# Split probabilities in two buffers, the last tile's transposes ahead of the value product before it, and the second router's inputs and logits made another way

### What does this kernel compute?

```python
x = x + L0_xattn(layernorm(x), ctx)   # 16 heads of 64, two key segments, LoRA
x = x + L0_ffn(layernorm(x))          # router, 8 experts of 1024 and a shared one
x = x + L1_xattn(layernorm(x), ctx)   # 8 heads of 32, 77 keys
x = x + L1_ffn(layernorm(x))          # 8 experts of 256:
#   logits = x2 @ router_w; probs = softmax(logits); top_p, top_e = top_k(probs, 2)
#   y = (gelu(xd @ w_in[e] + b_in[e]) @ w_out[e] + b_out[e]) * p; x2 += both choices' y
```

### Which lines change?

The split probabilities `ph` and `pl` get two buffers by the tile's parity, and ScalarE waits for the value product two tiles back. In the last step but one of the pipeline (t = 15) the transposes of tile 15 are issued before the value product of tile 14 instead of after it. The order of VectorE's step stays: add product 14 to x, statistics, low parts of tile 15.

In the second attention the normalised tiles for the router come from GpSimd (0 to 9 between its steps, 10 to 13 after the last), and the ScalarE and VectorE instructions for them are gone. In the last block the logits of tiles 10 to 15 are made straight with the tile stationary and the 8 router columns moving, 36 matmuls, tile group by tile group; the 12 wide matmuls, two copies and six transposes back are gone. VectorE takes the maximum of these logits before it chooses for tiles 0 to 9, and TensorE's counting matmuls move from behind expert 0's first product to behind expert 1's.

The diff (unchanged lines, and the declarations of semaphores and tiles, are cut):

```diff
@@ -823,7 +823,7 @@
...
     mx, su, inv = sb("mx", [P, H, NS]), sb("su", [P, H, NS]), sb("inv", [P, H, NS])
-    ph, pl = sb("ph", [P, CH, P], FR), sb("pl", [P, CH, P], FR)
+    ph, pl = sb("ph", [P, 2, CH, P], FR), sb("pl", [P, 2, CH, P], FR)
     ps_x = pb("ps_x", [P, 512])
...
@@ -915,16 +915,18 @@
...
                     transpose_x(t + 2, q)
+                if static and t == NT - 1:
+                    transpose_probs(t, q)
                 if not static or t >= 1:
...
                                 wait(pe, s_plo, 2 * t + i - 1)
-                        last = product(nc, ps_o[:, 0:D], (ph[:, ch, :], pl[:, ch, :]),
+                        last = product(nc, ps_o[:, 0:D], (ph[:, 1 - q, ch, :], pl[:, 1 - q, ch, :]),
                                        (Bh[:, b_o, ch, :], Bl[:, b_o, ch, :]), ch == 0, ch == CH - 1)
                     last.then_inc(s_o, 1)
-                if not static or 0 <= t < NT:
+                if not static or 0 <= t < NT - 1:
                     transpose_probs(t, q)
...
@@ -986,10 +988,10 @@
...
 
-        def low_probs(t):
+        def low_probs(t, q):
             for i, cs in enumerate(parts):
                 wait(dve, s_phi, 2 * t + i + 1)
-                nc.vector.tensor_tensor(pl[:, cs], probs_t[:, cs], ph[:, cs], ALU.subtract).then_inc(s_plo, 1)
+                nc.vector.tensor_tensor(pl[:, q, cs], probs_t[:, cs], ph[:, q, cs], ALU.subtract).then_inc(s_plo, 1)
 
...
@@ -1051,7 +1053,7 @@
...
             if not static or 0 <= t < NT:
-                low_probs(t)
+                low_probs(t, q)
             if static and ahead and t in ahead.AGGREGATED:
...
@@ -1073,12 +1075,9 @@
...
         total(1, 1)
-        low_probs(0)
+        low_probs(0, 0)
         if ahead:
-            steps(dve, step, [(1, 3), (3, 7), (7, 9), (9, 11), (11, 13), (13, 15)])
-            dve.wait_ge(s_aggr, 14)
-            ahead.later(dve)
-            steps(dve, step, [(15, NT + 1)])
+            steps(dve, step, [(1, 3), (3, 7), (7, 9), (9, 11), (11, 13), (13, 15), (15, NT + 1)])
             dve.wait_ge(s_bn, NT)
...
@@ -1106,11 +1105,11 @@
...
 
-        def high_probs(t):
+        def high_probs(t, q):
             wait(act, s_pt, t + 1)
-            wait(act, s_o, t)
+            wait(act, s_o, t - 1)
             for cs in parts:
-                nc.scalar.copy(ph[:, cs], probs_t[:, cs]).then_inc(s_phi, 1)
+                nc.scalar.copy(ph[:, q, cs], probs_t[:, cs]).then_inc(s_phi, 1)
 
...
@@ -1150,18 +1149,11 @@
...
             if not static or 0 <= t < NT:
-                high_probs(t)
+                high_probs(t, q)
 
         exponentials(1, 1)
-        high_probs(0)
-        if not ahead:
-            steps(act, step, [(1, 3), (3, NT - 3), (NT - 3, NT - 1), (NT - 1, NT + 1)])
-            return
-        steps(act, step, [(1, 3), (3, 11)])
-        for t in range(11, NT - 1):
-            step(t, t % 2)
-            ahead.normalise(act, *ahead.NORMALISED[t])
-        steps(act, step, [(NT - 1, NT + 1)])
+        high_probs(0, 0)
+        steps(act, step, [(1, 3), (3, NT - 3), (NT - 3, NT - 1), (NT - 1, NT + 1)])
 
...
@@ -1371,63 +1363,48 @@
...
 
-    NORMALISED = {11: (0, 3), 12: (3, 5), 13: (5, 7), 14: (7, 10)}
-
-    def normalise(self, act, t0, t1):
-
-        act.wait_ge(self.s_shift, 1 if t1 <= 8 else 2)
-        for t in range(t0, t1):
-            self.nc.scalar.activation(self.rows(t), self.g.X[:, t, :], ACT.Identity, bias=self.shift[:, t, :],
-                                      scale=self.g.rstd[:, t:t + 1]).then_inc(self.s_xn, 1)
-
-    def later(self, dve):
-
-        self.deviation.make(dve, 2)
-        self.normalise_later(range(Last.RT, NT - 2), self.s_later)
-
-    def normalise_later(self, tiles, made):
+    def normalise(self, eng, on, tiles, made):
 
         for t in tiles:
-            self.nc.vector.tensor_scalar(self.rows(t), self.g.X[:, t, :], self.g.mv[:, t, 0:1], self.g.rstd[:, t:t + 1],
+            on.tensor_scalar(self.rows(t), self.g.X[:, t, :], self.g.mv[:, t, 0:1], self.g.rstd[:, t:t + 1],
                              ALU.subtract, ALU.mult).then_inc(made, 1)
...
         self.deviation.make(dve, 3)
-        self.normalise_later(range(NT - 2, NT), self.s_later)
+        self.normalise(dve, v, range(NT - 2, NT), self.s_xn_last)
         dve.wait_ge(self.s_lg, 2)
...
         self.chain.link(dve, v.tensor_tensor(b.sh, self.ps_l, b.mx.to_broadcast([P, b.n, E]), ALU.subtract))
-        dve.wait_ge(self.s_later, NT - Last.RT)
-
-    def shifts(self, pool, t0, t1, made, done):
-
-        gp, shift = self.nc.gpsimd, self.shift[:, t0:t1, 0]
-        gp.tensor_tensor(shift, self.g.mv[:, t0:t1, 0], self.g.rstd[:, t0:t1], ALU.mult).then_inc(made, 1)
-        pool.wait_ge(made, done + 1)
-        gp.tensor_scalar(shift, shift, -1.0, None, ALU.mult).then_inc(self.s_shift, 1)
+        dve.wait_ge(self.s_xn_last, 2)
 
...
 
-        d, made = self.deviation, self.s_dev
+        gp, d, made, xn = self.nc.gpsimd, self.deviation, self.s_dev, self.s_xn
         pool.wait_ge(s_aggr, 8)
...
         d.end_on_gpsimd(pool, 0, made, d.BEGIN)
-        self.shifts(pool, 0, 8, made, d.LINKS)
+        self.normalise(pool, gp, range(0, 3), xn)
         probs(11, 1)
+        self.normalise(pool, gp, range(3, 7), xn)
         probs(12, 0)
+        self.normalise(pool, gp, range(7, 8), xn)
         pool.wait_ge(s_aggr, 10)
-        d.begin_on_gpsimd(pool, 1, made, d.LINKS + 1)
+        d.begin_on_gpsimd(pool, 1, made, d.LINKS)
         probs(13, 1)
-        d.end_on_gpsimd(pool, 1, made, d.LINKS + 1 + d.BEGIN)
-        self.shifts(pool, 8, Last.RT, made, 2 * d.LINKS + 1)
+        d.end_on_gpsimd(pool, 1, made, d.LINKS + d.BEGIN)
+        self.normalise(pool, gp, range(8, Last.RT), xn)
         probs(14, 0)
...
         probs(15, 1)
+        pool.wait_ge(s_aggr, 14)
+        d.on_gpsimd(pool, 2, made, 2 * d.LINKS)
+        self.normalise(pool, gp, range(Last.RT, NT - 2), xn)
+        pool.wait_ge(xn, NT - 2)
 
...
@@ -1683,18 +1658,23 @@
...
                     for i, (ts, ps, _, _) in enumerate(parts):
-                        pe.wait_ge(ahead.s_later, NT - RT)
+                        if i == 2:
+                            pe.wait_ge(ahead.s_xn_last, 2)
+                        else:
+                            pe.wait_ge(ahead.s_xn, NT - 2)
                         for k in range(DK):
...
                     pe.wait_ge(s_rl, 1)
-                    pe.wait_ge(s_xl, 3)
-                    for h, l, ps in ((xh, xl, ps_lt[:, 0, :]), (bh, bl, ps_lt[:, 1, 0:REST * P])):
-                        for k in range(DK):
-                            last = product(nc, ps, (rh[:, k, :], rl[:, k, :]), (h[:, k, :], l[:, k, :]), k == 0, k == DK - 1)
-                        last.then_inc(s_lt, 1)
+                    for i, (ts, _, h, l) in enumerate(parts):
+                        pe.wait_ge(s_xl, i + 1)
+                        for t in range(ts.start, ts.stop):
+                            cs = slice((t - ts.start) * P, (t - ts.start + 1) * P)
+                            for k in range(DK):
+                                last = product(nc, ps_l[:, t - RT, :], (h[:, k, cs], l[:, k, cs]), (rh[:, k, :], rl[:, k, :]), k == 0, k == DK - 1)
+                    last.then_inc(s_lg, 1)
                     for r in range(E + 1):
...
@@ -1706,11 +1686,7 @@
...
                                 last.then_inc(s_m1, 1)
-                        if r == 0:
-                            pe.wait_ge(s_lc, 2)
-                            for t in range(DT):
-                                last = nc.tensor.transpose(ps_l[:, t, :], lt[:, t, :], g.ident[0:E, 0:E])
-                            last.then_inc(s_lg, 1)
+                        if r == 1:
                             pe.wait_ge(s_sh, 1)
...
@@ -1799,8 +1775,6 @@
...
                                 pe.wait_ge(b_h, AHEAD)
-                            if n == 1:
-                                pe.wait_ge(s_bias_x, 1)
                             wait(pe, r_xl, n - 1)
...
@@ -1859,9 +1833,6 @@
...
                         a_.copy(h, ps).then_inc(s_xh, 1)
-                    for i, (t0, t1) in enumerate(((REST, DT), (0, REST))):
-                        act.wait_ge(s_lt, i + 1)
-                        a_.copy(lt[:, t0:t1, :].rearrange("p t d -> p (t d)"), ps_lt[:, i, 0:(t1 - t0) * P]).then_inc(s_lc, 1)
                     self.high_w1(act, 1)
...
@@ -1939,11 +1910,11 @@
...
                         v.tensor_tensor(l, ps, h, ALU.subtract).then_inc(s_xl, 1)
-                    top_two(nc, g, dve, self.chain, c)
-                    v.tensor_tensor(c.both, c.is1, c.is2, ALU.add).then_inc(s_both, 1)
                     dve.wait_ge(s_lg, 1)
...
                     v.tensor_tensor(b.sh[:], ps_l, b.mx[:].to_broadcast([P, DT, E]), ALU.subtract).then_inc(s_sh, 1)
+                    top_two(nc, g, dve, self.chain, c)
+                    v.tensor_tensor(c.both, c.is1, c.is2, ALU.add).then_inc(s_both, 1)
 
...
```

(10 more changed lines are left out.)

### Where does the old version spend its time?

The page is one execution under the profiler, slowest core; times in us unless marked ns, Lnnn a source line. Parts: engine busy times, 40 slices in busy tenths (PEclk is TensorE's granted clock), DMA queues, the critical chain, the costliest instruction groups (busy, mean ns, idle before and its releaser), DMA issues. The chain is left out here.

```text
span 856.6 us, 17265 instructions
## 1 busy us (share of the span) xinstructions
PE 786.8 (92%) x5871; PEld 735.2 (86%) x5871; DVE 624.6 (73%) x1286; ACT 455.0 (53%) x989; POOL 262.4 (31%) x309
## 2 busy tenths in 40 slices
PE   8898999996979999999999999888899879989974
PEld 6887999996579999999999999866789868969874
DVE  3789999996684447878888875776788758756655
ACT  2643333323555566777777755642556636626652
POOL 4313323231015620233323533240324306433440
PEclk9999999998999999999999999996999979999998
DMA  8991000001303258666777758922010003633325
GB/s 234 332 272 39 2 0 1 1 1 24 136 21 140 92 169 308 231 216 215 214 230 245 234 141 279 324 31 99 1 50 2 2 13 113 226 118 111 112 95 177
DMA packets 59555, 112.44 MB, mean 131 GB/s; under 512 B 8610, under 2 KB 46596, under 8 KB 52964
## 3 DMA queue, kind: packets, MB, share of 16 engines
q1 hardware_dynamic: 47908, 94.00, 33.5%
q0 software_dynamic: 9408, 15.53, 7.5%
q10 hardware_dynamic: 2176, 2.10, 0.8%
HBM read 82.91 MB, written 28.70 MB: 130 GB/s over the span
## 5 line engine op out<-in xcount | busy, mean ns | idle before, releaser
L2473 POOL DMA_INDIRECT accumulated<-m_yo,m_token x39 | 77.6, 1989 | 187.2 <-ACT m_yo L2628 152.9
L143 PE MATMUL e_ps_o<-e_w2h,e_hh 128*128 128x256 f32 x440 | 122.6, 279 | 4.4 <-DVE e_hl L2674 4.3
L145 PE MATMUL e_ps_o<-e_w2h,e_hl 128*128 128x256 f32 x440 | 121.8, 277 | 0.0
L144 PE MATMUL e_ps_o<-e_w2l,e_hh 128*128 128x256 f32 x440 | 121.7, 277 | 0.0
L2608 ACT ACTIVATE e_hf<-e_ps_h,e_b1s 128x256 f32<-128x256 f32 (+1 forms) x248 | 98.0, 446 | 41.8 <-PE e_ps_h L145 28.9
L143 PE MATMUL e_ps_h<-e_xh,e_w1h 128*128 128x256 f32 x384 | 110.8, 288 | 5.6 <-issue 5.6
L1171 POOL TENSOR_TENSOR at_pr<-at_pr,at_inv 128x1168 f32<-128x1168 f32 (+2 forms) x48 | 58.8, 1238 | 173.4 <-DVE at_inv L987 173.4
L144 PE MATMUL e_ps_h<-e_xl,e_w1h 128*128 128x256 f32 x384 | 108.4, 282 | 0.0
L145 PE MATMUL e_ps_h<-e_xh,e_w1l 128*128 128x256 f32 x384 | 108.2, 282 | 0.0
L143 PEld LDWEIGHTS e_ps_o<-e_w2h,e_hh 128*128 128x128 f32 x440 | 82.6, 188 | 5.3 <-DVE e_hl L2674 5.3
L2674 DVE TENSOR_TENSOR e_hl<-e_hf,e_hh 128x512 fp32r<-128x512 f32 (+1 forms) x124 | 71.4, 625 | 18.8 <-ACT e_hh L2614 18.8
(11 more groups left out here) (443 smaller groups left out, 2223.9 us busy)
## 6 DMA issues: line engine op xcount, KB each, us to landing
e_w1s<-in_m_w SPq DMA_DIRECT2D x24, 1024.0 KB, 4.9
e_w2s<-in_m_w SPq DMA_DIRECT2D x24, 1024.0 KB, 7.3
slots_in<-zero SPq DMA_DIRECT2D x20, 258.0 KB, 8.9
e_xin<-slots_in SPq DMA_DIRECT2D x16, 258.0 KB, 4.8
last_slots_in<-zero SPq DMA_DIRECT2D x14, 258.0 KB, 8.7
d_xin<-last_slots_in SPq DMA_DIRECT2D x10, 258.0 KB, 2.8
d_results<-last_results SPq DMA_DIRECT2D x10, 256.0 KB, 5.4
as_wk<-in_a_wk SPq DMA_DIRECT2D x4, 512.0 KB, 8.9
```

Of the source, the lines that this page charges most:

```text
L143: nc.tensor.matmul(out, lh, rh, start=start, stop=False)
L144: nc.tensor.matmul(out, lh, rl, start=False, stop=False)
L145: return nc.tensor.matmul(out, ll, rh, start=False, stop=stop)
L2473: nc.gpsimd.indirect_dma_start(out=g.acc, out_offset=bass.IndirectOffsetOnAxis(ap=token[:, n, a:a + 1], axis=0), in_=yo[:, q, a, :], in_of ...
```

### What were the times without the change?

| what | value |
|---|---|
| time, median of 3 runs (lowest, highest) | 857.92 us (855.84, 860.13) |
| the profiled execution's own time, and its span | 858.36 us, 856.6 us |
| mean granted TensorE clock | 0.965 |
| busy share: TensorE / weight load / VectorE / ScalarE / GpSimd | 92% / 86% / 73% / 53% / 31% |
| first attention's last step, TensorE idle from 194.06 us | until 196.38 us |
| VectorE in a step: adding the product to x, statistics | 0.42 us, 0.43 us |
| second attention's last value product | 684.87 to 686.9 us |
| the last block's first instruction | 692.17 us |
| TensorE clock 692.0 to 700.3, 700.3 to 704.0, 704 to 711 us | 0.50, 1.00, 0.76 |
| VectorE, choosing two experts for tiles 0 to 9 | 696.27 to 700.54 us |

### What was expected?

TensorE was taken as the limit in the steady steps, where the second buffer frees nothing; 2.3 + 1.3 - 2.2 + 2, given as about 3.2 us over 857.9, made 861.0 us, 8 times in 10 between 856.5 and 865.5.

### Faster or slower?

Change in run time: +1.5%.

| | before | changed |
|---|---|---|
| time, median (lowest, highest) | 859.02 us (855.84, 863.46) | 873.52 us (870.57, 874.37) |
| ratio to the kernel before | | 1.0149, 95% interval 1.0114 to 1.0185 |
| the profiled execution's span | 856.6 us | 872.1 us |
| mean granted TensorE clock | 0.965 | 0.955 |
| GpSimd busy | 262.4 us | 279.8 us |

The change costs 1.49%, which on 859.0 us is 12.8 us (9.8 to 15.9). The forecast was 861.0, with a range that ended at 865.5.

A forecast was written before the change was run, and what follows sets the result against it.

The forecast's parts named there:

- The first attention's end: Last steps of the first attention: TensorE waits for GpSimd's probabilities of tile 15, product 15 starts later; +2.3 us, +1.3 for clock.
- 2.3 + 1.3: First attention: 2.3 us for product 15 starting near 205.0 instead of 202.74, 1.3 us for a possibly halved clock.
- The second attention's end: End of second attention: GpSimd has the normalised tiles earlier than ScalarE, VectorE loses 3.9 us of work; last product 2.2 us earlier.
- The last block: Final block: choosing for tiles 0 to 9 and counting come later, GpSimd's slots 2 to 4 us after 709.05; +2 us.
- the narrow logits cost about what the wide ones did: Last block: the new logits' matmuls take about as long as the old ones and start earlier; no separate term.
- The path: Last block: later slots, scatters and slot loads reach TensorE, whose wait was 0.38 already with little slack; +2 us.
- The four terms: Whole kernel: 2.3 and 1.3 at first attention's end, -2.2 at second's, +2 in last block; given as about 3.2 us.
- end on the other side: Whole kernel not slower, about 856.5 us, if the clock stays up and the scatters' DMA waits absorb the later slots.

### Why was the prediction wrong?

**Main cause of the outcome.** The kernel became 1.49% slower (1.14% to 1.85%) through three separate losses, none of which is the whole. Each was put on the old kernel alone: the transposes of the last tile issued ahead of the previous tile's value product, with two buffers, cost 0.81% (0.45 to 1.17), the router's tiles on GpSimd 0.53% (0.22 to 0.83), the narrow logits and the later count in the last block 0.40% (0.11 to 0.69). The first is the largest by its middle value, but the intervals overlap.

What is sharp is the core of each in the traces of nine kernels. From the first attention's first value product to the next stage took 128.3 to 128.4 us in all four kernels with the old order and 131.7 to 132.0 in all five with the new one. From VectorE's last add of a product to the last block's start took 5.2 us in three kernels that give GpSimd nothing more to do there and 9.3 to 9.7 in four with all of them. From the last block's start to the end took 163.5 to 167.4 us in five kernels with the old block and 169.8 to 174.4 in three with the new one; the means differ by 5.6 us. An estimate from these rows, 3.6 + 4.1 + 5.6 = 13.3 us, is near the measured 12.8.

**The first attention's end was called right: 3.6 us.** I had said that TensorE would wait for GpSimd's probabilities (it waited 4.20 us), that VectorE, by its program's order, splits tile 15 only after it has added product 14, and that the clock would fall. The terms were 2.3 + 1.3, the traces show +3.6, and the granted clock of the 3.7 us behind the wait is 0.54. The Trainium skill, "TensorE: Matmul & The Clock Gate", section "HAM oscillation", says that a long wait between bursts of matmuls sends TensorE back to half clock; the trace agrees, with that 0.54. That two buffers free nothing in the steady steps fits the traces: from the first value product to the end of tile 14's transposes took 112.4 us with one and with two. In the time the transposes ahead cost 7.0 us (3.9 to 10.1), and the traces show only these 3.6.

**The second attention's end was called wrong: -2.2 us forecast, +1.0 in the trace, and 4.1 more behind it.** The failed step is that GpSimd, idle 1.7 to 3.4 us a step, would have the router's tiles earlier than ScalarE. It misread the idle time, which in two of six steps was only 0.4 us, and it did not price the work. A tile of 128x256 takes GpSimd 1.22 us (VectorE made four in 1.38 us), so four tiles and a tile of probabilities need 6.2 us in a step of 4.9. GpSimd had no idle time left in those steps. The 2.45 us wait that was removed came back as five waits of 2.57 us together, one of them (0.51 us) directly for GpSimd's probabilities, and the last value product stood 1.0 us later instead of 2.2 earlier. That 1.0 is not a loss shown: with the old second attention the same stretch took 83.7 to 85.6 us, as the clock stayed up or fell behind the 2.45 us wait, and with all of the tiles on GpSimd it took 84.0 to 85.3. What is shown is that the gain didn't come. The Trainium skill, "GPSIMD Engine Reference", section "Engine selection", advises VectorE for elementwise work and calls one-input operations on GpSimd roughly line-rate; the advice is borne out, but 1.22 us against 0.35 a tile is 3.5 times slower here, and the measurement decides.

**A cost that the prediction didn't have: GpSimd's drain.** At the block's end the DRAIN of GpSimd's queue ends about 6 us after its last instruction (5.9 before, 6.1 changed). Before, that instruction ended at 678.3, and the drain was hidden behind VectorE's work, done at 691.9. With four tiles more it ends at 691.5, and the next block, which could have begun at about 694, begins at 697.7: 4.1 us more between the last add and the block. Two kernels show the cause. With those four tiles back on VectorE the gap fell from 9.3 to 5.9 us. With one memset of 0.10 us added late to the old kernel, it rose from 5.2 to 7.4 us and the time by 0.37% (0.04 to 0.70). The prediction's sum had no term for it.

**The last block: +2 us forecast, slots 4.9 us later in the trace, 3.4 us (0.9 to 6.0) in time.** The direction was right. The mis-sized term is that the narrow logits cost about what the wide ones did. 36 matmuls of 8 columns took 7.7 us at a granted clock of 0.50, 0.21 us each; the wide ones took 3.8 us at the same clock. At the full clock 40 narrow matmuls took 4.6 us in the second attention of the kernel before, so 36 would take about 4.1 (an estimate from that): "about what the wide ones did" needed the full clock for the narrow ones alone. Where the wide ones had nearly the full clock, they took 2.3 us. The order, the choice of experts on VectorE and the count behind expert 1's first product, was named and does cost: with the order alone put back, the slots began 3.2 us sooner, and with the wide logits too another 3.4. The new order also made TensorE wait 2.6 us for VectorE's low part of an expert's weights, instead of 0.9 to 1.1.

The path was right only in part. The delay was to reach TensorE through the slots and their loads. In the changed kernel the first slots' transposes did wait 3.39 us for their load, where the longest such wait had been 0.7. But with the last block alone changed, the slots as late and the time 3.4 us longer, that wait was 0.2 us: TensorE itself came to those transposes 79.8 us after the block's start instead of 74.1, held up by the narrow matmuls and the wait for VectorE.

**The sum and the range.** The four terms add up to 3.4 us, not 3.2; the slip is small. The range ended at 865.5, and the measured difference put the kernel about 6 us above that (the median, 873.52, is 8.0 above). GpSimd's price, its drain and the narrow matmuls at half clock all pushed the same way; the drain had no term, and the other two were in the sum at a price too low. The way in which it was to end on the other side needed the clock to stay up and the scatters to absorb the later slots. The clock fell to 0.54, and the stretch from the slots to their first load was in no trace shorter than before (53.6 us before, 54.1 to 58.0 in the eight others).

**What stays open.** How much of the last block's delay reaches the end (0.9 to 6.0 us), where the transposes ahead cost more than the 3.6 us that the traces show, why GpSimd's drain lasts 5.9 us in this block when at the first attention's end it was over 0.1 us after its last work, and the order of the three losses by size: by the times alone the transposes come first, by the traces the last block.

### What carries over to other kernels?

Before work moves to an idle engine, take the price of one such instruction on that engine from a trace, multiply, and lay it beside the idle time of each step, not of the stage; then look at when the engine's queue, not its last instruction, is done, since the block here began only when the slowest drain had ended. An operand issued early helps only if what it needs is already there: here the transposes were put in front of a product that was ready, behind a wait for probabilities that were not, and the idle time also took the clock. Narrow matmuls are to be priced at the clock of the place where they will run. And a stretch of one trace against one other shows little: here code that nobody had touched differed by up to 5.8 us between traces, and what held was what every kernel with the same code had in common.

### What did the runs show of the hardware that was not expected?

- The drain of GpSimd's queue at the end of the block with the second attention ended 5.9 us after its last instruction in the kernel before and after a memset of 0.10 us (6.01 us from its start), and 6.1 us after it in the changed kernel, while VectorE's took 17 ns and ScalarE's 0.78 us. At the first attention's end it took 2.43 us, all but 0.1 of it the probabilities still running.
- 36 matmuls of 8 columns, back to back for 7.7 us, ran at a granted clock of 0.50 throughout in the changed kernel and in the three others that have them; the 512-wide products that followed had the full clock 4 us later.
- A wait of 2.45 us before the router's last transposes left the clock up in two kernels (16 transposes in 1.97 us) and was followed by the half clock in two others (20 in 3.94 and 4.04 us), with the same code there or with the transposes ahead alone. Behind the wait of 4.20 us at the first attention's end it fell in all five kernels.
- Part of a late start is given back by the clock within the block: in three kernels whose block was held up by GpSimd the wide logits ran at nearly full clock (0.90 to 0.94, against 0.50), and the slots began 15.2 us after the start instead of 16.9. That the end gains by it is not shown.
